# Graph layers on one core: another order of VectorE's work per batch, step groups spread over the batches, and another wait of the gathers

## The edit

In the soft passes, `weigh` and `leaky` stand directly behind the addition of the gathered rows, the scans (`prefix`) behind `leaky`, the mask `same` behind those, and the one-hots of batch i+2 at the end of step i instead of those of i+1 at the start. ACT does its exponentials before `nonlinear`. In the first pass the groups of steps come one per batch from batch 12 to 42 and two per batch for the last six; their rows are loaded one at a time into a ring, and the arrays `tile_hot` and `rho` are there twice. POOL waits for z of batch n-3 instead of n-6 there. Building of blocks begins at batch 49 instead of 48.

```diff
@@ -65,16 +65,18 @@
 NONE = 200.0
 GROUP = 5
 PASS_C = 216
-BUILD = {"mlp": (48, PASS_C, 9, 0), "gatv2": (0, PASS_C, 5, 1512), "gat": (0, PASS_C, 10, 2592)}
-NSP = 2592 + PASS_C * 10
+BUILD = {"mlp": (49, PASS_C, 9, 0), "gatv2": (0, PASS_C, 5, 1503), "gat": (0, PASS_C, 10, 2583)}
+NSP = 1 + 2583 + PASS_C * 10
 assert all(BUILD[a][3] + (BUILD[a][1] - BUILD[a][0]) * BUILD[a][2] == BUILD[b][3]
            for a, b in (("mlp", "gatv2"), ("gatv2", "gat"))) and NSP >= NS
 ROW_W = 4 * P
 THIRD = -(-SB // 3)
 THIRDS = [(0, THIRD), (THIRD, THIRD - 1), (2 * THIRD - 1, THIRD - 1)]
 assert THIRDS[-1][0] + THIRDS[-1][1] == SB
-LOAD_AT, HOT_AT, GROUPS_AT, KEYS_AT = (8, 22, 34), (11, 25, 37), (14, 27, 39), (22, 34, 46)
+TILES_AT, HOT_AT, KEYS_AT = (8, 13, 22), (11, 19, 30), (26, 38, 47)
+FIRST_GROUP, SINGLES = 12, 31
 LOADS = 4
+RING = 2
 class Layer:
...
@@ -257,8 +259,8 @@
             tile_lane = sb("tile_lane", [P, THIRD])
             tile_of = S["work"][:, :, :].rearrange("p k f -> p (k f)")[:, 0:THIRD * P].rearrange("p (b e) -> p b e", e=P)
             scratch = S["masks"][:, :, :, :].rearrange("p r a e -> p (r a e)").bitcast(BF16)
-            tile_hot, rho = (scratch[:, a * THIRD * P:(a + 1) * THIRD * P].rearrange("p (b e) -> p b e", e=P)
-                             for a in range(2))
+            tile_hots, rhos = ([scratch[:, a * THIRD * P:(a + 1) * THIRD * P].rearrange("p (b e) -> p b e", e=P)
+                                for a in pair] for pair in ((0, 1), (2, 3)))
         build_from, build_end, per_batch, first_step = BUILD[L.name]
         build_groups = [(k, min(GROUP, per_batch - k)) for k in range(0, per_batch, GROUP)]
...
@@ -347,7 +354,10 @@
         def step_groups(n):
-            return [(h, k + g, g) for h, (k, m) in enumerate(THIRDS) for g in range(m) if g // 2 == n - GROUPS_AT[h]]
+            return [(h, k + g, g) for h, (k, m) in enumerate(THIRDS) for g in range(m) if n == group_at(k + g)]
+
+        def group_at(q):
+            return FIRST_GROUP + (q if q < SINGLES else SINGLES + (q - SINGLES) // 2)
         relD = S["rel_rows"]
         Tv = S["T_" + L.name].rearrange("(n p b) w -> n p (b w)", p=P, b=B)
...
@@ -411,23 +421,30 @@
             def load_steps(n):
                 for h, (k, m) in enumerate(THIRDS):
-                    if n == LOAD_AT[h]:
+                    if n == TILES_AT[h]:
                         sp.wait_ge(step_stored, 16)
                         if h:
                             sp.wait_ge(tiles_hot, h)
-                            sp.wait_ge(groups_made, k)
                         sp.dma_start(tile_of[:, 0:m, :].rearrange("p b e -> p (b e)"),
                                      S["step_of"][k * P:(k + m) * P].unsqueeze(0).to_broadcast([P, m * P])
                                      ).then_inc(tiles_in, 16)
-                    g = (n - LOAD_AT[h]) * LOADS
-                    w = min(LOADS, m - g)
-                    if g >= 0 and w > 0:
-                        _, firsts = nc.values_load_multi_w_load_instructions(
-                            first_tile[0:1, k + g:k + g + w], engines=[sp.engine], min_val=0, max_val=NTP - P,
-                            skip_runtime_bounds_check_because="the least of a tile's number and the last window's")
-                        for j, first in enumerate(firsts):
-                            sp.dma_start(step_rows[:, g + j, :], S["tile_rows"][bass.ds(first, P), :]
-                                         ).then_inc(rows_in, 16)
+                g = (n - TILES_AT[0]) * LOADS
+                if 0 <= g < THIRD:
+                    load_rows(range(g, min(g + LOADS, THIRD)))
+                q = n - 5
+                if THIRD <= q < SB:
+                    sp.wait_ge(groups_made, q - THIRD + 1)
+                    wait(sp, rows_in[q % RING], 16 * ((q - THIRD) // RING))
+                    load_rows([q])
+
+            def load_rows(numbers):
+                _, firsts = nc.values_load_multi_w_load_instructions(
+                    first_tile[0:1, numbers[0]:numbers[0] + len(numbers)], engines=[sp.engine], min_val=0,
+                    max_val=NTP - P,
+                    skip_runtime_bounds_check_because="the least of a tile's number and the last window's")
+                for q, first in zip(numbers, firsts):
+                    sp.dma_start(step_rows[:, q % THIRD, :], S["tile_rows"][bass.ds(first, P), :]
+                                 ).then_inc(first_rows_in if q < THIRD else rows_in[q % RING], 16)
             def later_writes(n):
...
@@ -459,7 +476,7 @@
         def _(pool):
             for n in range(NB):
                 b = Batch(0, n)
-                wait(pool, z_made, b.used(1 if soft or n < GQ else GQ - 2))
+                wait(pool, z_made, b.used(1 if soft or n < GQ else 3))
                 for j in range(b.tiles()):
                     t = n * B + j
                     pool.indirect_dma_start(
...
@@ -561,28 +578,23 @@
                                         ).then_inc(hist_ready, 1)
             def step(i):
-                if L.window and (i + 1).exists():
+                if not soft and (i + 1).exists():
                     one_hots(i + 1)
                 p, d = i + (-1), i + (-2)
                 if soft and d.exists():
                     subtract_max(d)
                 if i.exists():
-                    if L.window:
-                        add_gathered(i)
+                    add_gathered(i)
                 if soft:
-                    if p.exists() and H > 1:
-                        prefix(p)
-                    if i.exists():
-                        same_destination(i)
                     if d.exists():
                         weigh(d)
                     if i.exists():
                         leaky(i)
-                    if p.exists() and H == 1:
+                    if p.exists():
                         prefix(p)
                     if i.exists() and H > 1:
                         heads_dot(i)
-                elif i.exists():
+                if i.exists():
                     same_destination(i)
                 if hist and i.exists():
                     count(i)
...
@@ -590,10 +602,12 @@
                     step_work(i.n)
                 if i.exists() and builds(i):
                     build_hots(i)
+                if soft and (i + 2).exists():
+                    one_hots(i + 2)
                 if isinstance(i.n, int) and i.n >= turns_at:
                     carry_tails(i.n)
-            tail_chain = Chain(dve, chain_t)
+            tail_chain = Chain(dve, chain_t) if soft else None
             def carry_tails(n):
                 v, through = nc.vector, S["through"]
...
@@ -668,9 +682,9 @@
                             dve.wait_ge(written, 16 * 2 * HEADS)
                         chain(v.tensor_scalar(tile_lane[:, 0:m], tile_of[:, 0:m, 0], float(NTP - P), None, ALU.min))
                         chain(v.tensor_tensor(tile_lane[:, 0:m], tile_lane[:, 0:m], S["lanes"][:, 0:m], ALU.add))
-                        v.tensor_tensor(tile_hot[:, 0:m, :], tile_of[:, 0:m, :], bc(tile_lane[:, 0:m], 2, [P, m, P]),
+                        v.tensor_tensor(tile_hots[h % 2][:, 0:m, :], tile_of[:, 0:m, :], bc(tile_lane[:, 0:m], 2, [P, m, P]),
                                         ALU.is_equal).then_inc(tiles_hot, 1)
-                    rho_h, mixed_h = rho[:, 0:m, :], tile_hot[:, 0:m, :]
+                    rho_h, mixed_h = rhos[h % 2][:, 0:m, :], tile_hots[h % 2][:, 0:m, :]
                     keys_h = S["keys"][:, k * P:(k + m) * P].rearrange("p (b e) -> p b e", e=P)
                     if n == KEYS_AT[h]:
                         dve.wait_ge(cols_copied, 3 * (k + m))
...
@@ -687,7 +701,7 @@
             if soft:
                 nc.vector.tensor_copy(att_of, S["att_bc"][:, :]).then_inc(att_placed, 1)
                 dve.wait_ge(att_placed, 1)
-            over_batches(-1, step, dve, start)
+            over_batches(-2 if soft else -1, step, dve, start)
             if hist:
                 dve.wait_ge(hist_used, NB)
                 nc.vector.tensor_copy(S["counts"][:, :], count_ps[0:HI, 0:P])
...
@@ -753,16 +767,16 @@
                 for h, q, g in step_groups(n):
                     act.wait_ge(groups_made, q + 1)
                     for to, a in ((S["src_lo"][:, q * P:(q + 1) * P], 0), (S["keys"][:, q * P:(q + 1) * P], 1),
-                                  (rho[:, g, :], 2)):
-                        if h and a == 2:
+                                  (rhos[h % 2][:, g, :], 2)):
+                        if h == 2 and a == 2:
                             act.wait_ge(tiles_hot, h + 1)
                         act.activation(to, build_ps[:, a * P:(a + 1) * P], ACT.Copy).then_inc(cols_copied, 1)
             def step(i):
+                if soft and (i + (-2)).exists():
+                    exponentiate(i + (-2))
                 if L.window and i.exists():
                     nonlinear(i)
-                if soft and (i + (-2)).exists():
```

(33 more changed lines are left out.)

## The program it belongs to

```python
# layer 0 (mlp): sums over each destination
m = maximum(concat(x[src], x[dst], edge32) @ W1 + b1, 0) @ W2 + b2
out = segment_sum(m, dst)
# layer 1 (gatv2, 4 heads): a softmax over the edges of each destination
xl, xr, e = x @ W_l + b_l, x @ W_r + b_r, edge16 @ W_e
logits = einsum('ehc,hc->eh', leaky_relu(xl[src] + xr[dst] + e, 0.2), att)
ex = exp(logits - segment_max(logits, dst)[dst])
out = segment_sum(xl[src] * (ex / segment_sum(ex, dst)[dst])[..., None], dst)   # then a batch norm, gelu
# layer 2 (gat, 1 head): the same with e = leaky_relu(s_src[src] + s_tgt[dst], 0.2), then elu
# layer 3 (mean): the mean of x[src] over each destination
x = layernorm(x + layer(x, ...))          # after each of the four
```

## The kernel as it stood

| | |
|---|---|
| time before, median of 3 runs | 7118.97 us (7106.94 to 7124.65) |
| the profiled execution's own time | 7117.68 us |
| its span | 7115.9 us |
| mean granted clock of PE | 0.56 |
| busy: PE, PEld | 5540.7 us (78%), 4913.0 us (69%) |
| busy: DVE, ACT | 4787.2 us (67%), 1435.3 us (20%) |
| busy: POOL | 4967.2 us (70%) |

### Profiler output for the unedited kernel

One profiled execution on the slowest core, in us unless ns is written; L12 is line 12 of the kernel. 1 busy time (PEld: TensorE's weight loads), 2 busy tenths in 40 slices (PEclk: granted clock), 3 DMA queues, 4 the chain that ended last, 5 costly groups with the idle time before them and its releaser, 6 DMA issues. The chain is left out here.

```text
span 7115.9 us, 134156 instructions
## 1 busy us (share of the span) xinstructions
PE 5540.7 (78%) x36891; PEld 4913.0 (69%) x36891; DVE 4787.2 (67%) x7961; ACT 1435.3 (20%) x4343; POOL 4967.2 (70%) x5209
## 2 busy tenths in 40 slices
PE   5777878887776788888787873588888888887299
PEld 4666767766665666666666653588888888887299
DVE  4447777777755778887877764567676676665455
ACT  1112222222212222222222221222222222221201
POOL 4776777777775777777777766377777777776434
PEclk6556565556655555555555555555555555555599
DMA  6646666656653555555555552544444444444397
GB/s 154 164 131 160 164 158 161 158 158 160 158 141 88 150 145 144 147 145 145 144 145 145 144 131 66 61 110 110 109 110 109 108 111 110 109 109 84 93 361 295
DMA packets 1384868, 995.18 MB, mean 140 GB/s; under 512 B 927343, under 2 KB 1293041, under 8 KB 1375058
## 3 DMA queue, kind: packets, MB, share of 16 engines
q1 hardware_dynamic: 906402, 750.00, 35.8%
q0 software_dynamic: 165856, 169.99, 13.5%
q10 hardware_dynamic: 312400, 72.71, 5.1%
HBM read 676.85 MB, written 315.92 MB: 140 GB/s over the span
## 5 line engine op out<-in xcount | busy, mean ns | idle before, releaser
L465 POOL DMA_INDIRECT gat_G<-gat_src,src_cols x1612 | 1530.7, 950 | 620.1 <-issue 483.3
L465 POOL DMA_INDIRECT mlp_G<-mlp_src,src_cols x1612 | 1539.3, 955 | 556.4 <-issue 479.2
L465 POOL DMA_INDIRECT gatv_G<-gatv_src,src_cols x1612 | 1531.8, 950 | 557.6 <-issue 465.2
L805 PE MATMUL gat_z<-gat_win,gat_hot 128*128 128x1 f32 x3234 | 721.0, 352 | 313.3 <-DVE gat_msg L549 218.8
L805 PEld LDWEIGHTS gat_z<-gat_win,gat_hot 128*128 128x128 f32 x3234 | 707.6, 330 | 356.6 <-issue 317.7
L801 PE MATMUL gatv_z<-attr_w,gatv_attrT 112*128 112x448 f32 x462 | 425.0, 1024 | 442.9 <-DVE gatv_msg L549 432.1
L841 PE MATMUL gat_sums<-gat_msg,gat_same 128*128 128x65 f32 x3234 | 713.9, 410 | 1.2 <-issue 1.2
L841 PEld LDWEIGHTS gat_sums<-gat_msg,gat_same 128*128 128x128 f32 x3234 | 708.3, 330 | 1.4 <-issue 1.4
L841 PE MATMUL gatv_sums<-gatv_msg,gatv_same 128*128 128x68 f32 x3234 | 699.2, 407 | 2.2 <-issue 2.2
L841 PEld LDWEIGHTS gatv_sums<-gatv_msg,gatv_same 128*128 128x128 f32 x3234 | 696.5, 325 | 2.5 <-issue 2.5
L841 PE MATMUL mlp_sums<-mlp_act_out,mlp_same 128*128 128x64 f32 x3234 | 627.6, 372 | 0.0
(11 more groups left out here) (494 smaller groups left out, 10664.8 us busy)
## 6 DMA issues: line engine op xcount, KB each, us to landing
mean_block<-blocks SPq DMA_DIRECT2D x74, 1568.0 KB, 9.9
sums_gatv<-gatv_out_rows SPq DMA_DIRECT2D x231, 252.0 KB
sums_gat<-gat_out_rows SPq DMA_DIRECT2D x231, 231.0 KB
blocks<-gat_build_area SPq DMA_DIRECT2D x216, 245.0 KB
mlp_rel<-rel_rows SPq DMA_DIRECT2D x231, 224.0 KB
sums_mlp<-mlp_out_rows SPq DMA_DIRECT2D x231, 224.0 KB
gatv_rel<-rel_rows SPq DMA_DIRECT2D x231, 224.0 KB
gat_rel<-rel_rows SPq DMA_DIRECT2D x231, 224.0 KB
```

What stands on the lines that cost most here:

```text
L465: pool.indirect_dma_start(out=G[:, b.gq, j * L.gathered:(j + 1) * L.gathered], out_offset=None, in_=L.gather_table, in_offset=bass.Indirec ...
L805: last = pe.matmul(z[b.q % 2][:, j * w:(j + 1) * w], hot[:, b.q, j, :], win[:, b.q, j, part * w:(part + 1) * w], start=not ax and part == ...
```

## Forecast, written ahead of the run

GpSimd's in-order gathers were taken as the limit, so gains come only where it waits for z: 12 + 12 us in the second and third passes and 14 in the first, 38 us, giving 7081 us, range 7045 to 7112.

## On the chip

Run time stayed within half a per cent, up by 0.43%.

The changed kernel takes 7150.84 us (median of 9 runs, 7140.64 to 7164.49) against 7120.93 us before (9 runs): ratio 1.0043, 95% interval 1.0032 to 1.0053. It is slower by 0.4%, where 7081 us was forecast. The profiled execution took 7111.16 us, 40 us under that median, so its rows give where time moved but understate the loss.

A forecast was written before the change was run, and what follows sets the result against it.

The forecast's parts named there:

- That GpSimd is the limit: Where the change acts: GpSimd starts one gather per 1.25 us, 0.94 us busy; about 6050 of 7119 us, none removed.
- The soft passes: Second and third pass: 12 us gained in each, of 33 and 37 us open in GpSimd's waits for z.
- z comes 1.05 to 1.9 us earlier: Second and third pass: mask and, in the second, scans move behind the weighing; covers the second pass's mean wait, 0.7 us.
- the last steps of a pass, which carry tails: Long steps at a pass's end: their waits for z are not covered by the earlier z.
- The start of a pass: Second and third pass: waits for z at the start are not covered by the earlier z.
- The first pass: 300:600, 33 us lost with two groups per batch: one group should stall the batch pipeline less, 14 us gained.
- slower gathers: First pass, 300:600: gathers themselves were slower too, 0.99 us, a reason to count only 14 us.
- The shorter lead: Early first pass: stalls stay, GpSimd held three batches back loses three of 8.8 us, no other gain: 7145 us; slower 0.10.

## Looking back

### Why the prediction was wrong

**What decided the outcome.** The changed kernel is 30 us slower (7150.84 against 7120.93 us) because the first pass lost more than the soft passes gained. In the first pass every batch that makes a group of steps is a closed loop: the group on TensorE, its copies on ScalarE, window loads that ScalarE issues only behind those copies, and then the next z and the next group on TensorE. Such a batch takes 10.2 us where GpSimd's seven gathers take 8.8. The change makes 31 such batches in a row, and shortens from six batches to three the lead with which GpSimd could bridge the lag (how far the additions fall behind 8.8 us per batch). With ScalarE's window loads issued ahead of its copies, and all else of the change in place, the kernel took 7070.74 us, 0.9913 (0.9891 to 0.9936) of the kernel before, where the changed kernel took 1.0050 (in an earlier set of runs), and GpSimd's waits for z in the first pass fell from 63 to 3.7 us. That shows the loop as the cause of the loss.

**That GpSimd is the limit** was right. In steady state both kernels start a gather every 1.25 us (about 480 in 600 us), and what GpSimd waits for z shows in the span: 28 us more of waits in the first pass and 24 us more of span, 59 us less of waits with the loop opened and 51 us less of span than in the changed kernel.

**The soft passes (24 us forecast, 22 us measured)** were right in mechanism and size: the new order alone took 7090.1 us where the kernel before took 7112.4. (In the traces the gathers of the two passes span 32 us less.) The term used was that z comes 1.05 to 1.9 us earlier. In one batch of the second pass z began 3.15 us behind the addition of the gathered rows before (3001.24 to 3004.39) and 1.39 us behind it after (3005.58 to 3006.97), 1.76 us earlier. The waits that stayed, 21 and 29 us, are nearly all in the last steps of a pass, which carry tails, as forecast: those of the second pass lie behind 4220 us, and 22.6 of the third pass's 28.6 us behind 6480. The start of a pass, also named, keeps little: 6 us in the third and none in the second.

**The first pass (14 us gained forecast, 33 us lost against the kernel before, about 55 against the new soft order alone)** is the step that failed. Of the 33 us that were missing in 300:600, about 22 were waits for z and 11 slower gathers (0.99 us instead of 0.94). The prediction took them for the price of two groups per batch, and gave back 14 of them because one group per batch stalls the pipeline less. Per batch that is so:

| batch of the first pass | granted clock | us | over 8.8 us | per group |
|---|---|---|---|---|
| two groups (before) | 0.50 | 15.1 | 6.3 | 3.1 |
| one group | 0.51 | 12.5 | 3.7 | 3.7 |
| two groups (before) | 0.63 | 12.8 | 4.0 | 2.0 |
| one group | 0.68 | 10.2 | 1.4 | 1.4 |

But a batch with one group is still slower than GpSimd's gathers, and what the span pays is not the lag but the part of it that the lead doesn't cover. Before, the three bursts made 33, 30 and 34 us of lag, and in each of the two pauses between them, six or seven batches without groups, about 13 us were won back. So of 97 us only 22 came through as waits of GpSimd (beyond the 0.3 us that pass anyhow). Spread out, the groups made less lag, 67 us from 225.87 to 583.36, but without a pause and with half the lead, and 51 us of it came through. With the longer lead it was 48 of 86 us; more batches ran at 12.5 us in that trace. The prediction read the stall as the weight of two groups and never asked which wait in such a batch ends last. The rows for it were in the trace before (the copy waits 9.26 us for a group's last matmul, the window loads follow the copies of the second group, TensorE idles 3.8 us before the next z):

```profile
276.36 0.28 ACT L759 ACTIVATE src_lo<-mlp_build_ps 128x128 bf16<-128x128 f32 x1 [9.26 <-PE mlp_build_ps L881]
...
279.76 1.33 ACTq L167 DMA_DIRECT2D mlp_win<-mlp_dst  x3
...
282.65 1.19 PE L801 MATMUL mlp_z<-attr_w,mlp_attrT 128*128 128x256 f32 x2 [3.80 <-issue]
```

**The shorter lead** was named as the strongest way to slower: stalls as before, 26 us lost to them, no gain in the soft passes, 7145 us. That it lies near to the measured time is luck, for the soft passes did gain, and the first pass lost twice as much. By the medians, with the soft order in place, the spread groups alone cost 24.5 us (7114.6 against 7090.1), the shorter lead alone 24.5 us (7114.6), both 55 us (7144.9). With the loop opened the lead is worth nothing: 7070.7 us with three batches, 7072.9 with six.

The Trainium skill, on the page Perfetto Trace Analysis under Optimization Strategy, says to look at the gaps of the engine that is optimized for, to find which wait blocks it, and that a gap that repeats the same can mean too little room for the next tile. The repeating gap of 1.8 us on GpSimd fits the first half: the wait for z led to the loop. More room was not what was missing here: three more batches of lead bought 30 us and left 57 us of waits in the trace, the order on ScalarE took nearly all of them.

**Left open.** The changed kernel's runs spread over 54 us (7114 to 7168) and both its profiled executions are short ones, so where some 30 of the 55 us lie no trace shows. In the traced executions the first pass is 22 us longer with the groups spread, 33 with the shorter lead and 27 to 29 with both than with the soft order alone. With the loop opened the runs spread over 5 us (7069 to 7074), so that part of the loss hangs on the loop too. That the long executions are those in which more batches run at 12.5 instead of 10.2 us fits; in the two traces of the changed kernel only three batches with one group did. No trace of a long one was taken, so it is argued and not shown.

### What to carry to other kernels

Before spreading a piece of work over more iterations, find out whether an iteration with one piece is fast enough for the limiting engine: here a round trip between two in-order engines was paid in every such iteration, so one piece was still too slow, and spreading took away the pauses in which the lag was won back. Loads for a later iteration do not belong behind an instruction that waits for another engine; moved ahead of it, they took the waits of the limiting engine from 63 to 3.7 us. A lead of the limiting engine covers short bursts and no lag that goes on, so the two are to be judged together: the lead's length mattered by 25 to 30 us with a lag and by nothing without.

### What the runs showed of the hardware

The same loop of waits ran at two paces, and they differ in TensorE's granted clock. In the changed kernel with the longer lead a batch with one group took 10.2 us in 280:400 with a granted clock of 0.68 and 12.5 us in 430:550 with 0.51, which is nearly all at the 1.2 GHz level; the 14 sums of a batch took 3.23 us there (2.06 in the fast stretch of the changed kernel's timeline). A batch has the same instructions in both stretches. At either pace TensorE waited 3.8 us per batch for the windows (3.78 in the slow stretch, 3.79 in the changed kernel at 10.2 us). The kernel before has both paces as well: batches with two groups took 15.1 us at 0.50 and 12.8 at 0.63.

Some single gathers of the stretch took 1.6 to 2.6 us instead of 0.94. They lie beside VectorE's long operations over 128x1664 elements for the steps: in the run with the loads ahead of the copies one of 2.32 us at 334.74 beside 1.89 us at 334.35, in the changed kernel one of 2.57 us at 370.07 beside 1.88 us at 369.94. The prediction saw slower gathers in this stretch, and the change leaves that work in place. That the one slows the other was not tested.

The Trainium skill, on the page TensorE: Matmul & The Clock Gate under What's actually happening, tells of two states, 1.2 and 2.4 GHz, set by how busy the engine has lately been. The rows agree as to the two levels. What tipped the loop from one pace to the other at about 417 us no row here shows: just before, TensorE idled 4.17 us ahead of z, and in the changed kernel, which idled 4.11 us at the same batch, the sums behind it took 1.94 us and the pace stayed.
